# Four graph blocks on one core: small TensorE jobs, attention head rows and part of two aggregated tiles in another order

**Trace summary.** How to read it: one execution, slowest core, us unless ns; L and a number is a source line. 1 busy time by engine, 2 the same in 40 slices (tenths; PEclk the granted TensorE clock), 3 DMA queues, 4 the chain that set the end, 5 groups by cost and what they waited for, 6 DMA issues and landing times.

```text
span 1579.3 us, 14359 instructions
## 1 busy us (share of the span) xinstructions
PE 1471.1 (93%) x5653; PEld 868.7 (55%) x5653; DVE 771.9 (49%) x1119; ACT 382.4 (24%) x609; POOL 302.5 (19%) x308
## 2 busy tenths in 40 slices
PE   4998997899999999999999999999999999996676
PEld 2344554456874557844444444447447546645676
DVE  6433797897774113332112244212112215479997
ACT  1132333232221222211001100110110112326786
POOL 2788888800000001101000111000000002100000
PEclk9999999899999999999999999999999999898999
DMA  9988343345331023371200043801001003210021
GB/s 225 274 265 252 90 121 80 91 133 183 129 133 41 0 73 85 85 152 48 73 0 0 23 130 89 170 15 47 0 4 57 0 1 105 74 44 33 34 58 42
DMA packets 57105, 136.59 MB, mean 86 GB/s; under 512 B 17886, under 2 KB 29488, under 8 KB 56403
## 3 DMA queue, kind: packets, MB, share of 16 engines
q1 hardware_dynamic: 23964, 75.92, 16.1%
q0 software_dynamic: 18800, 47.76, 11.7%
q10 hardware_dynamic: 14270, 11.94, 2.8%
HBM read 109.33 MB, written 22.93 MB: 84 GB/s over the span
## 4 chain that ended last, share of the span: by engine, by line
PE 66%; POOL 14%; DVE 9%; issue 8%; DMA 2%; ACTq 0%; ACT 0%; SPq 0%; DVEq 0%; POOLq 0%
PE ps L802 31%; POOL edge_table L659 13%; PE ps L865 12%; PE ps L858 11%; PE ps L871 8%; DVE arena L1786 3%; PE ps L796 2%; DVE arena L1397 1%; DVE max_t L1710 1%; DVE arena L1731 1%; PE ps L778 1%; DMA arena<-in_L_gnn_basis 1%; PE ps L1008 1%; DMA arena<-x_resid 1%; PE ps L969 1%
## 5 line engine op out<-in xcount | busy, mean ns | idle before, releaser
L802 PE MATMUL ps<-arena 128*125 128x512 f32 x1360 | 615.0, 603 | 0.0
L802 PEld LDWEIGHTS ps<-arena 128*125 128x125 f32 x1360 | 250.8, 191 | 284.0 <-issue 283.8
L659 POOL DMA_INDIRECT edge_table<-arena x160 | 219.8, 1373 | 77.5 <-issue 77.5
L865 PE MATMUL ps<-z_rel,wide 125*125 125x512 f32 x800 | 188.5, 395 | 1.6 <-DVE z_rel L1471 1.6
L858 PE MATMUL ps<-arena 125*125 125x512 f32 x400 | 172.7, 592 | 0.0
L865 PEld LDWEIGHTS ps<-z_rel,wide 125*125 125x125 f32 x800 | 147.5, 185 | 39.5 <-DVE z_rel L1471 2.4
L1397 DVE SCALAR_TENSOR_TENSOR arena<-arena,att 128x1024 f32<-128x1024 f32 x116 | 143.1, 1280 | 8.1 <-DMA arena<-in_L_gnn_basis 7.9
L871 PE MATMUL ps<-z_sage,counts 125*125 125x512 f32 x600 | 144.4, 399 | 0.0
L1063 PE MATMUL ps<-arena 125*125 125x129 f32 x800 | 105.3, 292 | 37.2 <-DVE arena L1786 36.7
L778 PE MATMUL ps<-arena 128*128 128x512 f32 x240 | 115.1, 628 | 16.8 <-DMA arena<-in_L_gnn_basis 8.8
L1150 ACT ACTIVATE arena<-ps 128x500 f32<-128x500 f32 x80 | 46.5, 583 | 332.0 <-PE ps L796 332.0
(11 more groups left out here) (197 smaller groups left out, 1329.7 us busy)
## 6 DMA issues: line engine op xcount, KB each, us to landing
arena<-in_L_gnn_basis SPq DMA_DIRECT2D x120, 512.0 KB, 5.2
x_resid<-arena POOLq DMA_DIRECT2D x30, 250.0 KB, 2.7
adj_weight<-arena ACTq DMA_DIRECT2D x50, 122.1 KB
counts<-adj_count POOLq DMA_DIRECT2D x1, 6103.5 KB, 34.7
arena<-adj_weight SPq DMA_DIRECT2D x2, 2929.7 KB
arena<-x_resid POOLq DMA_DIRECT2D x20, 250.0 KB, 3.1
arena<-in_L_gnn_W POOLq DMA_DIRECT2D x4, 1024.0 KB, 6.9
arena<-gat_rows SPq DMA_DIRECT2D x6, 625.0 KB, 4.6
```

The source lines that it names most:

```text
L659: pool.indirect_dma_start(table_d, bass.IndirectOffsetOnAxis(slot[:, c:c + 1], 0), rec[:, c, :], None, bounds_check=last_slot, oob_is_err= ...
L802: last = pe.matmul(bank, lhsT=hT_tile(g)[:, k, :], rhs=w(k), start=(k == 0), stop=(k == KT - 1))
L865: last = pe.matmul(bank, lhsT=wide[0:P, g % 2, k, r, :], rhs=z_rel[0:P, k, r, s, :], start=(k == 0 and r == 0 and s == 0), stop=(k == NT - ...
```

**Starting point.**

- median of 3 runs: 1579.59 us (1576.79 to 1580.0)
- profiled execution: 1580.86 us, its span 1579.3 us
- busy PE, DVE, ACT, POOL: 1471.1, 771.9, 382.4, 302.5 us
- chain of waits by engine: PE 66%, POOL 14%, DVE 9%, issue 8%, DMA 2%
- chain, largest lines: PE L802 31%, POOL L659 13%, PE L865 12%, PE L858 11%

**Computes.**

```
h = relu(layernorm(x))
# RGCN, twice: w_r = sum_b att[r, b] * basis[b]      (30 bases, 2 relations)
agg = segment_sum(sigmoid(h[col] @ gate_w[type]) * h[col] @ w[type], row)
h   = agg + h @ root + bias                           (relu after the first)
# convolution, twice: relu(diag * (x @ W0) + segment_sum(edge_vals * (x @ W1)[src], dst) + b)
# SAGE, three times:  h @ W_self + (segment_sum(h[src], dst) / degree) @ W_neigh + b
# attention, 4 heads of 128:
logit = leaky_relu(a_src . h_src + a_dst . h_dst);  ex = exp(logit - segment_max(logit, src))
out   = segment_sum(ex / segment_sum(ex, src) * h_dst, src)
x = x + out
```

**Modification.**

1. On TensorE, the carry of the ranks is multiplied after basis block 1 instead of 2, the faults after block 4 instead of 6, and the places are turned after block 5 instead of 6.
2. Pairs 12 to 44 are spread over all ten tiles of the first layer's products. The last five pairs come after the products. Behind each stands a fifth of the matmuls of the first two aggregated tiles, over nine of their ten source tiles, in banks 2 and 3 (those of the products), from a widened copy in the place of the weights. The last tenth follows the last pair. The load of the next layer's weights waits for both tiles.
3. At the start of attention, head 0's tops read the spread scores out of the banks instead of from a copy; the scores of the last tiles are copied ahead of the last mask; the head rows are made after product tile 3 instead of 5, and head 3's scores are spread after tile 5 instead of 3.

```diff
-PAIR_TILES = 9
+PAIRS_LAST = PAIRS - NT // 2
+EARLY_TILES = 2
+SLICES = 5
-    return min(PAIRS, PAIRS_FIRST + -(-(PAIRS - PAIRS_FIRST) * (t + 1) // PAIR_TILES))
+    return PAIRS_FIRST + -(-(PAIRS_LAST - PAIRS_FIRST) * (t + 1) // NT)
...
+        wide_early = rounded("wide_early", [128, EARLY_TILES, NT, 2, P], WTS_AT)
...
+        def agg_bank(g):
+
+            return 2 + g if g < EARLY_TILES else 6 + g % 2
...
+                if l == RGCN0:
+                    pool.wait_ge(agg_mm, EARLY_TILES)
                 load_layer(l + 1)
...
+                if n == 1:
+                    carry_ranks()
                 if n == 2:
-                    carry_ranks()
                     turn_fields()
-                if n == 6:
+                if n == 4:
                     sum_faults()
+                if n == 5:
                     turn_places()
...
+            def aggregate_early(terms):
+
+                for t, k, r, v in terms:
+                    pe.wait_ge(widened_early, t + 1)
+                    pe.matmul(ps[0:P, agg_bank(t), :], lhsT=wide_early[0:P, t, k, r, :], rhs=z_rel[0:P, k, r, v, :],
+                              start=(k == 0 and r == 0 and v == 0), stop=False)
+
+            early_terms = [(t, k, r, v) for t in range(EARLY_TILES) for k in range(NT - 1) for r in range(2) for v in range(2)]
+
+            def aggregate_last(t):
+
+                pe.wait_ge(widened, t + 1)
+                for r in range(2):
+                    for v in range(2):
+                        last = pe.matmul(ps[0:P, agg_bank(t), :], lhsT=wide_early[0:P, t, NT - 1, r, :], rhs=z_rel[0:P, NT - 1, r, v, :],
+                                         start=False, stop=(r == 1 and v == 1))
+                last.then_inc(agg_mm, 1)
...
+            pe.wait_ge(split_done, splits_before(RGCN1))
+            per_slice = -(-len(early_terms) // SLICES)
+            for i in range(SLICES):
+                pair(PAIRS_LAST + i)
+                aggregate_early(early_terms[per_slice * i:per_slice * (i + 1)])
...
-                pe.wait_ge(split_done, splits_before(RGCN1))
                 for t in range(NT):
-                    aggregate_tile(RGCN0, t)
+                    if t < EARLY_TILES:
+                        aggregate_last(t)
+                    else:
+                        aggregate_tile(RGCN0, t)
...
+                node_scores(NT - 2)
                 transpose_tile(GAT, NT - 1)
-                node_scores(NT - 2)
                 node_scores(NT - 1)
...
-                    if h >= 2:
-                        pe.wait_ge(adrow_ready, h - 1)
+                    if h == 2:
+                        pe.wait_ge(first_tops, 1)
+                    if h == 3:
+                        pe.wait_ge(headrow_ready, 2)
...
                     pe.wait_ge(top_ready, 1)
+                    pe.wait_ge(adrow_ready, 2)
                     for v in range(2):
-                        pe.wait_ge(adrow_ready, 3 + v)
...
                     if t == 3:
+                        spread_tops()
+                    if t == 5:
                         spread_scores(3)
-                    if t == 5:
-                        spread_tops()
-                pe.wait_ge(headrow_ready, 1)
...
+            wait_tiles(act, NT)
+            for i in range(SLICES):
+                if i < EARLY_TILES:
+                    widen_early(i)
+                empty_pair(PAIRS_LAST + i)
             store_pair(PAIRS - 1)
...
-            widen(0)
+            for t in range(EARLY_TILES):
+                widen_last(t)
+            widen(EARLY_TILES)
...
+                if t == NT - 1:
+                    copy_scores(0)
+                    copy_hT(GAT, NT - 1)
+                    copy_scores(1)
                 act.wait_ge(agg_mm, agg_before(SAGE2) + t + 1)
                 act.activation(counts[0:P, t, :], counts[0:P, t, :].bitcast(F32), ACT.Relu, bias=far[0:P, :], scale=-FAR).then_inc(masked, 1)
-            copy_scores(0)
-            copy_hT(GAT, NT - 1)
-            copy_scores(1)
...
-            copy_ad_row(0)
             copy_ad_row(1)
             for t in range(NT):
                 high_part(GAT, t)
                 if t == 1:
                     copy_ad_row(2)
                 if t == 3:
+                    copy_head_rows()
+                if t == 5:
                     copy_ad_row(3)
-                if t == 5:
-                    copy_head_rows()
...
+            for m in range(PAIRS_LAST + HEATS_AHEAD, PAIRS):
+                next_heat(m)
...
+                    row = ps[0:P, 5:8, :].rearrange("p n c -> p (n c)")[:, 0:NODES] if h == 0 else ad_rows[0:P, h, :]
...
+                    if h == 0:
+                        dve.wait_ge(adrow_mm, 1)
+                    else:
+                        dve.wait_ge(adrow_ready, h)
                     for t in range(NT):
                         tile_top(h, t)
+                    if h == 0:
+                        dve.engine_nop().then_inc(first_tops, 1)
                     finish_tops(h)
```

More of the change, by code:

```diff
@@ L350, in build @@
         widened = sem("widened")
+        widened_early = sem("widened_early")
         agg_mm = sem("agg_mm")
@@ L370, in build @@
         adrow_mm = sem("adrow_mm")
+        first_tops = sem("first_tops")
         adrow_ready = sem("adrow_ready")
@@ L847, in rest_terms @@
                 pe.wait_ge(rest_out, rest_tiles_before(l) + NT)
+            def aggregate_early(terms):
[11 more added lines that the diff above has]
+                last.then_inc(agg_mm, 1)
             def aggregate_tile(l, t):
                 g = NT * l + t
-                if g >= 2:
+                if g >= EARLY_TILES + 2:
                     pe.wait_ge(agg_out, g - 1)
-                bank = ps[0:P, 6 + g % 2, :]
+                bank = ps[0:P, agg_bank(g), :]
                 if is_conv(l):
@@ L929, in remainder @@
                     rest_terms(RGCN0)
-                pe.wait_ge(split_done, splits_before(RGCN1))
+                    pe.wait_ge(widened_early, 2 * EARLY_TILES)
+                    aggregate_early(early_terms)
                 for t in range(NT):
-                    aggregate_tile(RGCN0, t)
+                    if t < EARLY_TILES:
+                        aggregate_last(t)
+                    else:
+                        aggregate_tile(RGCN0, t)
                     if t >= 2:
@@ L1171, in high_part, with widen_early, widen_last @@
                     act.activation(hh[0:P, t, :, 0:LAT], bank.rearrange("p (h f) -> p h f", h=HEADS), ACT.Copy).then_inc(zact_out, 1)
+            def widen_early(t):
+                act.activation(wide_early[0:P, t, 0:NT - 1], typed[0:P, 0:NT - 1, :, t * P:(t + 1) * P], ACT.Copy).then_inc(widened_early, 1)
+            def widen_last(t):
+                act.activation(wide_early[0:P, t, NT - 1], typed[0:P, NT - 1, :, t * P:(t + 1) * P], ACT.Copy).then_inc(widened, 1)
             def widen(g):
                 t = g % NT
-                if g >= 2:
+                if g >= EARLY_TILES + 2:
                     act.wait_ge(agg_mm, g - 1)
@@ L1199, in _ @@
                 act.wait_ge(raw_stored, 96 * PAIRS)
-            widen(0)
+                act.wait_ge(rest_used, rest_before(RGCN1))
+                for t in range(EARLY_TILES):
+                    widen_early(t)
+            for t in range(EARLY_TILES):
+                widen_last(t)
+            widen(EARLY_TILES)
             for n in range(3):
                 act.wait_ge(stage_out[n], 32 * len(range(n, PAIRS, 3)))
-            widen(1)
-            for t in range(2, NT):
+            for t in range(EARLY_TILES + 1, NT):
                 widen(t)
@@ L1708, in tile_top @@
                 def tile_top(h, t):
-                    step(dve.tensor_tensor_reduce(max_t[:, :, :], ad_rows[0:P, h, :].rearrange("p (k c) -> p k c", k=NT), counts[0:P, :, t * P:(t + 1) * P].bitcast(F32),
+                    row = ps[0:P, 5:8, :].rearrange("p n c -> p (n c)")[:, 0:NODES] if h == 0 else ad_rows[0:P, h, :]
+                    step(dve.tensor_tensor_reduce(max_t[:, :, :], row.rearrange("p (k c) -> p k c", k=NT), counts[0:P, :, t * P:(t + 1) * P].bitcast(F32),
                                                   1.0, NEG, ALU.subtract, ALU.max, top[0:P, h, t:t + 1]))
@@ L1737, in remainder @@
                         smaller(1)
-                    dve.wait_ge(adrow_ready, h + 1)
+                    if h == 0:
+                        dve.wait_ge(adrow_mm, 1)
+                    else:
+                        dve.wait_ge(adrow_ready, h)
                     for t in range(NT):
                         tile_top(h, t)
+                    if h == 0:
+                        dve.engine_nop().then_inc(first_tops, 1)
                     finish_tops(h)
                 dve.wait_ge(x3_in, 16)
-                dve.wait_ge(adrow_ready, HEADS)
+                dve.wait_ge(adrow_ready, HEADS - 1)
                 def head_shares(h):
```

**Effect.** Faster: a run takes 1.0% less time than it did.

| | before | after |
|---|---|---|
| median | 1578.70 us (4 runs, 1576.79 to 1580.0) | 1564.71 us (4 runs, 1562.99 to 1566.51) |
| ratio | | 0.9899, 95% interval 0.9881 to 0.9917 |
| profiled execution, span | 1580.86, 1579.3 us | 1562.99, 1561.4 us |

The ratio times 1578.7 us makes the change 16 us faster (13 to 19 by the interval); the two medians lie 14.0 us apart. The two spans lie 17.9 us apart, since the profiled execution of before was slower than its four timed runs, and that of after the fastest of its four.

What follows compares the result with a forecast made beforehand. TensorE was taken to bound most of the kernel, but not where the change acts. From 1579.6 us, 13 for front and products and 9 for attention came off: 1557.6, so 1558 us, between 1550 and 1570 in 8 cases of 10.

Steps and rivals of the forecast that it cites:

- the attention: Attention's start: VectorE's 7.73 us wait for head rows goes, tops start some 2 us sooner; 9 us left after TensorE's cost.
- the products: First layer's products: of some 24 us of TensorE waiting, 13 us come off, with 4 us from earlier scatter in it.
- The front: Start of GpSimd's edge scatter: faults and carry asked for earlier on TensorE let it start about 4 us sooner.
- The slow way that was named: First layer's products: VectorE's basis 2 sums delay epilogues and second weights, TensorE waits at each slice; 1584 us.
- the cost on TensorE: Attention's start: the third spread waits until head 0's tops are done, 1 to 2 us on TensorE.
- the two things that the forecast took away: Attention's start: scores no longer behind the 1.33 us mask, head 0 skips its 1.2 us copy; tops some 2 us sooner.

**Why the prediction came out as it did.**

The total was forecast at 1558 us and measured at 1564.7, inside the range of 1550 to 1570. Two of its terms missed in opposite directions, so that it stayed inside owes something to luck: 9 us forecast for the attention did not come, and the products gave 5 us more than forecast.

**Main cause.** Most of the 16 us come from the first layer's products. With the new distribution of the pairs and the filled tail alone, the kernel took 1567.7 us, ratio 0.9909: 14 us (12 to 17). Pairs stand on all ten product tiles and the last five behind them, so TensorE waits less for pair data from VectorE and ScalarE: 26.0 us in 60 to 400 us before, 17.8 with this part alone, 11.1 with the earlier front beside it. Beside the waits it is the clock: with this part alone the same 1790 matmuls up to the second layer took 3.9 us less. The fill is a large part of the gain: with the aggregated matmuls moved behind the last pair, all else kept, the kernel lost 10 us of its 16, and four waits of 8.3 us in all are seen directly.

**The front** was forecast at 4 us, as part of the 13 us for front and products. The first scatter moved by 3.6 us, and the earlier carry, faults and places alone made the kernel 3 us faster (0.9980, 0.9969 to 0.9992). This term held.

**The products** were forecast at 13 - 4 = 9 us, for the reason that VectorE stays nearly full. The mechanism was right, the size was not: 14 us. Twenty-four microseconds of TensorE's waits were in view, and the forecast discounted them by more than half. In the whole change these waits shrank by 15 us, and the clock, which the forecast left out, added 4.7 us: the granted clock between 180 and 372 us rose from 0.96 to 0.99, and was 0.95 again with the fill moved away and the gaps back. The slow way that was named, VectorE's sums delaying the work behind the products and TensorE waiting at each slice of the fill, did not happen: in both kernels the second layer's 304 matmuls run in 104.88 us, and the slices wait 0.56 us in all.

**The attention** was forecast at 9 us, and this is the step that failed: that VectorE's 7.73 us wait for the head rows comes off nearly whole, that tops start 2 us sooner, and that the cost on TensorE is only 1 to 2 us. With this part alone the kernel took 1583.0 us, 2 us slower (1.0002 to 1.0025). Three things were in its place.

1. The wait had little slack behind it. VectorE's first attention product also needs an exp, and that exp stands in ScalarE's list behind TensorE's last product and a table load. The way from TensorE's last transpose to that product takes 4.76 us after; before, VectorE came 7.7 us behind the transpose (1427.80 to 1435.49). So even with TensorE on time only 2.9 us were to be had. The forecast did say that attention can't pass the last product, but gave the way behind it no length. With relu and exp of two steps placed earlier in ScalarE's list, the kernel fell to 1557.6 us, 6.5 us under the whole change; 4.5 us of it are seen between the third SAGE layer and the first attention matmul, the rest lies within the two intervals. The Trainium skill, "PSUM — Partial Sum Buffer", section "Engine vs sequencer instructions", says that ScalarE's queue is strictly first in, first out; the trace agrees, with 5.64 us of VectorE's waiting. The table load in that list took 1.28 us; "ScalarE: Activation LUTs" in the Trainium skill, section "What ACT_TABLE_LOAD costs", gives about 1283 ns for the load, and the trace agrees. The same passage adds about 1380 ns of drain for every switch. This trace shows none, and the measurement decides: the relu ahead ended at 1414.91 us, the load began at 1414.93 and the exp at 1416.22.
2. TensorE was made later. Reading head 0's scores straight from the banks holds them until head 0's tops are done, and TensorE waited 2.57 us for that. With the copy put back that wait is gone, and the 16 matmuls behind it take 7.13 us instead of 8.72. The way into the attention was then 4.0 us shorter in the trace, while the kernel's time, 1561.3 us, was 1.7 us lower and not clearly so. Held against the kernel before, only the wait counts, as one block of 16 took 8.83 us there too, a little later (1400.93): the wait took TensorE from 17.3 to 15.0 us ahead, and at its last transpose it was 15.1.
3. The scores gained nothing. At the last aggregation the kernel was 18.8 us ahead; the first spread began 19.5 us ahead (1352.28 against 1371.75) but took 4.50 us instead of 2.35, and the tops started only 17.3 us ahead (1359.18 against 1376.50). Nor did the two things that the forecast took away hold anything up before: the last copy of scores waited for TensorE, not for the mask, and the tops waited for the score columns from TensorE until 1376.04, when the copy of the row had ended at 1375.35.

```profile
1371.24 0.37 ACT L1240 ACTIVATE arena<-ps 8x250 f32<-8x250 f32 x1 [2.30 <-PE ps L969]
...
1376.04 0.24 DVE L1703 COPY arena<-ps 125x80 f32<-125x80 f32 x1 [8.91 <-PE ps L1033]
```

So 3.7 of the 18.8 us were lost on TensorE by its last transpose (15.1 us ahead), against 1 to 2 in the forecast. The slack of 2.9 us gave most of it back, and the attention began 18.0 us ahead. The trace of before alone already showed it: there the first exp ran from 1431.28 to 1432.53 us, and VectorE's product, which needs it, began at 1435.49, only 3.0 us later.

```profile
1427.80 0.27 PE L1025 MATMUL ps<-ident,arena 125*20 125x125 f32 x1
...
1431.28 1.25 ACT L1302 ACTIVATE arena<-arena 125x1250 f32<-125x1250 f32 x1
...
1435.49 1.45 DVE L1786 TENSOR_TENSOR arena<-arena 125x1250 f32<-125x1250 f32 x1
```

Two things stay open. The new order of the score products was not run by itself, so the 4.50 us of the first spread are read from traces alone. And the earlier exp was run only on top of the whole change, so no run shows what the earlier head rows are worth with it.

**What to carry to other kernels.**

Where an engine waits in short pieces for another that is nearly full, spread the demand over the whole stage and put work that needs nothing new between the last pieces: here it was worth 14 us, and taking the filling away again cost 10. Before a wait is priced at its full length, follow the other operands of the same consumer and write down how late they come without it; the smallest gap is the most that can be gained. It was 2.9 us here, for a wait of 7.73. An operand read straight from a bank keeps the bank, so a saved copy can become a wait of the engine that fills it.

**What the runs showed of the hardware.**

The same six matmuls of 8x512 took 2.35 us in the kernel before and 4.50 us after. Windows of after around them:

```profile
1344.00:1348.00 4.00, 2.07 (x18) 1.37 (x17) 3.12 (x7) 1.20 (x3) 0.00 (x0) 1.00 0.11 37
1348.00:1352.00 4.00, 3.05 (x18) 1.64 (x16) 0.33 (x1) 1.26 (x3) 0.53 (x1) 0.64 0.26 68
1352.00:1357.00 5.00, 4.72 (x9) 2.57 (x9) 0.00 (x0) 1.36 (x2) 2.19 (x2) 0.50 0.14 12
```

After a stretch in which TensorE was busy 2.07 of 4 us, the granted clock was 0.64 and then 0.50, the lower of its two levels (1.2 GHz), for the whole spread. Before, the clock had fallen too (0.57 from 1367 to 1371 us), but was up again for the spread (0.99 from 1371 to 1374 us). The Trainium skill, "TensorE: Matmul & The Clock Gate", section "What's actually happening", says that a gate sets the array's clock by how busy it has been; the trace agrees here, with 1.00 falling to 0.50. The small pieces of TensorE work between waits began 0.7 us earlier here and ended 1.5 us later relative to the work ahead of them.

Not every fall followed a gap. Windows of before, where the third block of 16 product matmuls took 8.83 us instead of 7.13:

```profile
1389.00:1400.00 11.00, 11.00 (x26) 4.62 (x26) 10.69 (x19) 3.01 (x4) 0.00 (x0) 1.00 0.20 76
1401.00:1405.00 4.00, 4.00 (x6) 1.67 (x7) 3.90 (x7) 1.21 (x1) 0.00 (x0) 0.57 0.00 0
```

TensorE had been busy for all of the 11 us ahead, and the clock fell to 0.57 all the same; ten of those 26 matmuls were the spreads' 8x512. What set it off no run here shows. By the busy time of the profile alone it is not explained, and the measurement decides.

VectorE's max over 1250 elements took 1.46 us from the banks and 1.46 us from SBUF: where the operand lies made no difference to its duration.
